# Scatter and gather of expert rows: each token tile waits for the landing of the tile before it

**Trace summary.** The page is one execution under the profiler, slowest core; times in us unless marked ns, Lnnn a source line. Parts: engine busy times, 40 slices in busy tenths (PEclk is TensorE's granted clock), DMA queues, the critical chain, the costliest instruction groups (busy, mean ns, idle before and its releaser), DMA issues. The chain is left out here.

```text
span 1067.7 us, 19701 instructions
## 1 busy us (share of the span) xinstructions
PE 863.2 (81%) x6264; PEld 696.4 (65%) x6265; DVE 702.9 (66%) x1573; ACT 437.9 (41%) x988; POOL 360.1 (34%) x371
## 2 busy tenths in 40 slices
PE   3588888888888763888988887698997899999881
PEld 2455555555555433777877786577886899988771
DVE  5367776767777403677777875377753677766887
ACT  1126656666666551333343333133532455442220
POOL 4323234234421001333333332003776000007885
PEclk8669999999999665999999998699999899999996
DMA  2887999899998417244554451412853455544443
GB/s 69 221 192 176 239 255 237 209 261 235 231 238 203 107 41 145 61 95 94 109 119 97 92 110 60 152 41 69 266 207 128 143 171 174 159 134 148 123 128 114
DMA packets 193873, 161.55 MB, mean 151 GB/s; under 512 B 82448, under 2 KB 179344, under 8 KB 190736
## 3 DMA queue, kind: packets, MB, share of 16 engines
q1 hardware_dynamic: 177168, 133.45, 49.0%
q0 software_dynamic: 6144, 16.79, 5.0%
q10 hardware_dynamic: 10496, 10.49, 3.2%
HBM read 80.86 MB, written 75.37 MB: 146 GB/s over the span
## 5 line engine op out<-in xcount | busy, mean ns | idle before, releaser
L573 DVE TENSOR_REDUCE neg_m<-ps_s 128x2 f32<-128x512 f32 x256 | 169.1, 688 | 44.2 <-PE ps_s L329 44.1
L463 ACT ACTIVATE probs<-ps_t 128x512 f32<-128x512 f32 x256 | 147.0, 598 | 81.8 <-PE ps_t L335 77.7
L329 PE MATMUL ps_s<-k_stack,q_stack 48*128 48x256 f32 x512 | 121.6, 343 | 54.5 <-DVE neg_m L573 41.8
L329 PEld LDWEIGHTS ps_s<-k_stack,q_stack 48*128 48x128 f32 x512 | 78.6, 201 | 111.6 <-DVE neg_m L573 55.1
L106 PE MATMUL ps_f<-xg,w_sgu 128*128 128x512 f32 x576 | 144.1, 401 | 5.9 <-DMA xg<-x2T_parts 5.3
L106 PEld LDWEIGHTS ps_f<-xg,w_sgu 128*128 128x128 f32 x576 | 108.1, 193 | 28.2 <-DMA xg<-x2T_parts 5.5
L335 PE MATMUL ps_t<-q_stack,k_stack 49*128 49x256 f32 x512 | 121.1, 341 | 2.5 <-ACT probs L463 2.5
L1764 POOL DMA_INDIRECT w_gu<-expert_outputs,pos x64 | 65.0, 1016 | 152.6 <-DMA expert_outputs<-rows 134.8
L106 PE MATMUL ps_g<-w_qkv,x_hl 128*128 128x512 f32 (+1 forms) x384 | 89.6, 382 | 18.6 <-DVE w_qkv L499 11.2
L1327 PE MATMUL ps_f<-w_sdn,hid_hl 128*128 128x256 f32 x576 | 81.4, 293 | 17.0 <-DVE hid_hl L1632 8.6
L1753 POOL DMA_INDIRECT expert_rows<-x_all,pos x64 | 68.7, 1074 | 77.2 <-DVE pos L1591 58.0
(11 more groups left out here) (180 smaller groups left out, 1688.5 us busy)
## 6 DMA issues: line engine op xcount, KB each, us to landing
stacks<-q_hl SPq DMA_DIRECT2D x48, 256.0 KB, 2.7
stacks<-k_hl SPq DMA_DIRECT2D x48, 256.0 KB, 4.1
q_stack<-stacks SPq DMA_DIRECT2D x32, 384.0 KB, 6.2
k_stack<-stacks SPq DMA_DIRECT2D x32, 384.0 KB, 9.7
expert_rows<-no_rows ACTq DMA_DIRECT2D x16, 640.0 KB, 5.5
rows<-expert_rows SPq DMA_DIRECT2D x79, 128.0 KB, 2.1
expert_outputs<-rows SPq DMA_DIRECT2D x79, 128.0 KB, 1.8
heads_out<-o_sb SPq DMA_DIRECT2D x32, 256.0 KB, 9.8
```

What stands on the lines that cost most here:

```text
L329: by_query = pe.matmul(ps_s[n % 2][:, k * N:(k + 1) * N], q[q_rows, slab, k * P:(k + 1) * P], kk[q_rows, slab, :], start=True, stop=True)
L463: act.activation(probs[:, n % RING], ps_t[n % 2].rearrange("p (t q) -> p t q", t=TT), ACT.Exp).then_inc(exp_done, 1)
L573: dve.tensor_reduce(neg_m[c][:, :, row], ps_s[n % 2].rearrange("p (t k) -> p t k", t=TT), AX.X, ALU.max, negate=True).then_inc(max_done, 1)
```

**Starting point.**

| What | Value |
|---|---|
| time, median of 3 runs | 1075.08 us (1066.47 to 1076.87) |
| profiled execution, its own time | 1069.54 us |
| span in the profile | 1067.7 us |
| TensorE busy | 863.2 us, 81% |
| VectorE busy | 702.9 us, 66% |
| GpSimd busy | 360.1 us, 34% |
| GpSimd, 64 scatters | 68.7 us, 1074 ns each |
| GpSimd, 64 gathers | 65.0 us, 1016 ns each |

**Task.**

```python
shared = silu(x @ shared_w_gate.T) * (x @ shared_w_up.T) @ shared_w_down.T
shared = shared * sigmoid(x @ shared_gate_w.T)
probs = softmax(x @ gate_w.T)
rw, sel = top_k(probs, 2)
rw = rw / rw.sum(axis=-1, keepdims=True)
combine = zeros((N, 16)).at[arange(N)[:, None], sel].set(rw)
g, h = split(einsum('nd,edf->nef', x, w_gate_up), 2, axis=-1)
expert_out = einsum('nef,efd,ne->nd', silu(g) * h, w_down, combine)
out = layernorm(x + expert_out + shared)
```

**Change tried.** At each tile after the first, GpSimd waits until the tile just before it has landed (both of its transfers), where it waited for the tile four back, whose semaphore it shares. The number of transfers, their data, their order and all other waits are unchanged.

```diff
             for t in range(TILES):
-                if t >= RING4:
-                    pool.wait_ge(rows_moved[t % RING4], sent(t - RING4))
+                if t >= 1:
+                    pool.wait_ge(rows_moved[(t - 1) % RING4], sent(t - 1))
                 for k in range(2):
                     pool.indirect_dma_start(out=xs, out_offset=bass.IndirectOffsetOnAxis(ap=pos[:, k, t:t + 1], axis=0),
                                             in_=tile(t), in_offset=None).then_inc(rows_moved[t % RING4], 16)
...
             def gather(m):
                 for t in (2 * m, 2 * m + 1):
-                    if t >= RING4:
-                        pool.wait_ge(rows_moved[t % RING4], fetched(t - RING4))
+                    if t >= 1:
+                        pool.wait_ge(rows_moved[(t - 1) % RING4], fetched(t - 1))
                     for k in range(2):
                         pool.indirect_dma_start(out=moved[t][:, k, :], out_offset=None, in_=ys,
                                                 in_offset=bass.IndirectOffsetOnAxis(ap=pos[:, k, t:t + 1], axis=0)
                                                 ).then_inc(rows_moved[t % RING4], 16)
```

**Forecast.** The prediction took GpSimd's chain of indirect transfers to bound the kernel where the change acts. Scatter +51 and gather +40 made +91 us, lowered to +85 for quicker landings: 1,160 us, range 1,135 to 1,183.

**Effect.** New time over old: 1.0932, so slower.

| | Before | After |
|---|---|---|
| median | 1070.78 us (10 runs, 1062.05 to 1078.53) | 1171.94 us (10 runs, 1159.10 to 1177.23) |
| ratio | 1 | 1.0932, 95% interval 1.0866 to 1.0998 |
| profiled execution, its own time | 1069.54 us | 1164.70 us |
| span in the profile | 1067.7 us | 1162.9 us |

The kernel became 101 us slower by the medians. The page of the kernel after: the span, the busy time of each engine, and the chain that ended last, by engine and by line.

A forecast was written before the change was run, and what follows sets the result against it.

The forecast's parts named there:

- the round trip as the cause: Scatter and gather: the change removes no work but adds a round trip to each tile; +91 us before the deduction.
- the scatter's delay passes to the end: Scatter: TensorE's early work is already over, so all of the scatter's +51 us delays the experts.
- the end follows the last gather by 13 us: End of the kernel: the span ends 13.0 us after the last gather's issue, and stays about 13 us after it.
- the last combine wait for the last landing: After the gather: the end follows the last gather, whose combine was read as starting at 1057.48 us.
- VectorE wait in its combines: Gather stage: VectorE waits in its combines and holds back the late chunks, but the end stays gather's end plus about 13 us.
- The scatter's size: Scatter: 4.4 us per tile, by 32 about 141 us, against 90 until the last landing before; +51 us.
- The gather's size: Gather: 4.3 us per tile, 138 us, against 98 before; +40 us.
- the square roots between the gathers would fit into the waits: Gather: the normalisation's roots, now standing between gathers, fit into the landing waits; no size of its own.
- The deduction of 6 us: Whole sum: landings go quicker with fewer transfers in flight, so +91 us is lowered to +85.
- the sum of 91 us: Both stages: scatter +51 and gather +40 us, before the deduction for quicker landings.

**Why the prediction was right in its cause, and short in its size.**

The forecast was 85 us slower, 1,160 us with a range from 1,135 to 1,183; measured were 1171.94 us, 101 us more than before. The direction, the round trip as the cause and the range held. Two terms of the sum did not, and the way from the last gather to the end was misread.

**The main cause.** GpSimd issues two indirect transfers per tile, one every 1.26 us when nothing holds it up, and a transfer usually lands 2.4 to 2.8 us after the start of its issue; the shortest landing in any profile took 2.4 us. With four tiles in the ring that landing was hidden behind later issues; waiting for the tile just before shows it at each of 31 tiles, in two stages that both set the end. The scatter's first-to-last time went from 87.0 to 139.1 us and the gather's from 95.5 to 143.8, together 100.4 us of the 101. With the wait two tiles back, and still a wait at almost every tile, the kernel took 1075.05 us beside 1071.26, so neither the number of waits nor a smaller number of open transfers explains it.

**That the scatter's delay passes to the end: right.** The forecast said that TensorE had run out of early work, so all of the scatter's growth would delay the experts. With the wait moved in the scatter alone the kernel took 48.1 us more. With the whole change TensorE's wait for the first scattered rows grew from 6.13 us to 36.48, by 30.4 us, while the scatter grew by 52.1. The early chunks were late too: VectorE waits 7.5 and 12.0 us for rows to be sent before it may overwrite their tiles, and TensorE 19.7 us for VectorE. Those waits lie inside the scatter's time and do not lengthen the stretch behind it (135.1 us to the first gather, where it was 135.7).

**That the end follows the last gather by 13 us: right, but by another path.** It was 13.0 us before and 13.1 after, and with the wait moved in the gather alone the kernel took 44.6 us more. The forecast had the last combine wait for the last landing. But the combine that it read as the last, 2.8 us after the last issue, is that of the pair before; the last pair's combine starts 6.0 us after the issue, 3.3 us after its rows have landed, in both kernels. The chain of the kernel before shows what lies between:

```profile
1054.70 0.94 POOL w_gu L1764
...
1055.66 0.24 POOL f_var_e L1771
...
1055.99 0.73 POOL f_rstd L1773
...
1056.83 0.09 DVE x_all L1721
...
1057.56 1.25 DVE x_all L1704 x4
...
1060.80 1.25 DVE x_all L1704 x4
```

Behind the last gather (L1764) GpSimd computes the square roots of an earlier pair (L1771, L1773); VectorE normalises that pair (L1721) and only then combines the last two pairs (L1704). So the end follows GpSimd's last issue through the square roots, and not the last landing. The same holds within the stage: the forecast had VectorE wait in its combines, but in the kernel after it waits for GpSimd's square roots, 55.3 us in 14 waits where it was 6.2 us in 7:

```profile
DVE x_all L1721 <- POOL f_rstd L1773: 55.3, 14, 15.5
```

**The scatter's size, forecast at +51 and measured at +52.1: right, in part by luck.** A tile was put at 1.3 us from first to second issue, 2.8 to the landing and 0.3 to wake up, 4.4 in all; the mean was 4.45 (1.37 from the first to the second issue, 3.08 from there to the next tile's first). But the 3.08 is not a steady value: its median is 2.69 (landing 2.4 plus wake-up 0.27) and its largest 6.39. The 2.8 was picked between the shortest and the median landing of the kernel before, 2.4 and 3.1; that the mean came out at 2.8, from a median of 2.4 and a few landings of up to 6.1, is luck.

**The gather's size, forecast at +40: too small; it was +48.3.** The sum put a tile at 4.3 us, with a landing of 2.8, near the median, and 0.2 to wake up. The mean step was 4.60: 1.31 from first to second issue, and 3.28 to the next tile's first, of which 0.26 is the wake-up and 3.0 the landing. Over 31 steps the missing 0.3 us make 9 us, about the 8.3 us by which the term fell short. This chain waits for every landing, so it pays the mean, with its tail (landings up to 4.4 us), and not the median. That the square roots between the gathers would fit into the waits did hold: in the kernel after GpSimd's idle time is about 1.0 us behind one and 2.0 without.

**The deduction of 6 us: wrong.** From the sum of 91 us the forecast took off 6 because landings should go quicker with fewer transfers open. The scatter's median landing did fall, from 3.1 to 2.4 us, but the sum already stood on 2.8, and the slow landings put the mean back there; the gather's median only went from 2.9 to 2.8. Without the deduction the forecast would have been 91 us.

The Trainium skill, in "DMA: Bandwidth & Descriptors", section "Anatomy of one DMA — SWDGE (gpsimd) path", puts a GpSimd transfer at about 2.0 us fixed, most of it the receipt of the last write, plus its bytes at 436 GB/s; for 128 rows of 1 KB that is an estimate of 2.3 us. The trace agrees for an undisturbed scatter (2.40 us) and is somewhat longer for a gather (2.7 at the least); the means here, 2.8 and 3.0, are longer still.

**What to carry to other kernels.**

A ring of transfers is deep enough when the transfer that it waits for is, at the moment of the wait, older than a landing takes. Here a wait for two tiles back met transfers about 3.8 us old (an estimate, three issues of 1.26 us) against a usual landing of 2.4 to 2.8, and cost between nothing and 0.8% (the 95% interval), with GpSimd still held up 9.2 us by five slower landings; a wait for one tile back met transfers 1.3 us old and cost 9.3%. So compare the age at the wait with the landing in the profile before counting buffers. When every landing is waited for, sum with means that include the long landings; and look at what a wait for several semaphores costs, here 0.52 us more each time.

**What the runs showed of the hardware that was not expected.**

A landing can take over twice as long beside large loads: up to 6.1 us in the kernel after, where the median is 2.4. Its timeline has GpSimd's three longest waits in the scatter close behind loads of a group of activations, two of 512 KB at a time:

```profile
740.50 0.99 SPq L1244 DMA_DIRECT2D xg<-x2T_parts  x2
...
747.59 1.13 POOL L1753 DMA_INDIRECT expert_rows<-x_all,pos  x1 [5.43 <-DMA expert_rows<-x_all,pos]
...
766.31 1.02 SPq L1244 DMA_DIRECT2D xg<-x2T_parts  x2
...
773.39 1.21 POOL L1753 DMA_INDIRECT expert_rows<-x_all,pos  x1 [5.33 <-DMA expert_rows<-x_all,pos]
...
810.40 26.18 SPq L1244 DMA_DIRECT2D xg<-x2T_parts  x4
...
816.39 1.20 POOL L1753 DMA_INDIRECT expert_rows<-x_all,pos  x1 [4.37 <-DMA expert_rows<-x_all,pos]
```

The usual idle time there is 1.70 us, so these three cost 5.43 + 5.33 + 4.37 - 3 x 1.70 = 10 us of the scatter's 139.1. A fourth pair of loads, the end of the last load row, comes with a wait of 2.19 us only. Over this scatter the 11 transfers that were under way beside such a load took 4.0 us to land on average, the other 53 took 2.6; and in all six profiles every scatter transfer recorded with more than 4 us to land had such a load beside it. In the gather the longest idle time, 3.69 us, ends at 1030.48 beside the last such loads, issued from 1026.19. No run took these loads away, so that they are the cause is read from the records' times only; some longer landings in the gather (an idle time of 3.02 us before the issue at 1076.17, say) have no such neighbour, and stay unexplained.

Waiting for two semaphores ahead of one indirect transfer made the way from the landing to the issue longer: with the wait at every second tile, for both tiles before, it took 0.76 to 0.79 us at all 30 waits, where a wait for a single semaphore took 0.26 to 0.27. That run has an extra instruction of GpSimd's sequencer at each of these waits; whether the instruction itself or something about the second semaphore takes the time, no run separates.
